# Folding two linear attention mixtures into one map each, and turning edge flags as bfloat16

**Profiler page.** How to read it: one execution, slowest core, us unless ns; L and a number is a source line. 1 busy time by engine, 2 the same in 40 slices (tenths; PEclk the granted TensorE clock), 3 DMA queues, 4 the chain that set the end, 5 groups by cost and what they waited for, 6 DMA issues and landing times. The chain is left out here.

```text
span 2341.9 us, 36095 instructions
## 1 busy us (share of the span) xinstructions
PE 1713.4 (73%) x9958; PEld 1423.9 (61%) x9958; DVE 1251.8 (53%) x3643; ACT 588.6 (25%) x1948; POOL 1067.5 (46%) x1066
## 2 busy tenths in 40 slices
PE   3367877788778976999355556677788883689991
PEld 3244556577666566999344545566667772589991
DVE  6345677554466665122485546456667678642213
ACT  3122222123222531332122111223222223113330
POOL 0466666664562001555104766557656553025550
PEclk9677898898899965999777778888989897569996
DMA  5433333332231043676613333223322220447766
GB/s 101 140 88 91 83 86 83 87 80 62 69 82 28 0 135 115 213 216 207 153 32 88 82 91 89 74 78 84 80 70 77 73 66 0 146 122 214 209 205 173
DMA packets 157985, 244.24 MB, mean 104 GB/s; under 512 B 53354, under 2 KB 95853, under 8 KB 157543
## 3 DMA queue, kind: packets, MB, share of 16 engines
q0 software_dynamic: 48384, 134.19, 20.9%
q1 hardware_dynamic: 107290, 106.27, 16.1%
q10 hardware_dynamic: 2124, 1.54, 0.3%
HBM read 210.48 MB, written 31.21 MB: 103 GB/s over the span
## 5 line engine op out<-in xcount | busy, mean ns | idle before, releaser
L701 POOL DMA_INDIRECT es_rows<-table,eall x784 | 822.2, 1049 | 680.7 <-SPq L690 268.5
L780 ACT ACTIVATE es_oneT<-bank 125x512 bf16<-125x512 f32 x244 | 145.7, 597 | 944.3 <-remote 457.9
L719 PE MATMUL bank<-es_rows,es_won 128*125 x976 | 284.5, 441 | 39.0 <-DVE es_won L832 28.5
L719 PE MATMUL bank<-es_msg,es_one 128*125 128x264 f32 x976 | 271.1, 426 | 35.0 <-DVE es_msg L835 25.1
L719 PEld LDWEIGHTS bank<-es_rows,es_won 128*125 128x125 f32 x976 | 200.6, 216 | 77.9 <-issue 45.2
L719 PEld LDWEIGHTS bank<-es_msg,es_one 128*125 128x125 f32 x976 | 192.2, 207 | 77.4 <-DVE es_msg L835 32.3
L727 PEld LDWEIGHTS bank<-es_stage,es_oneT 125*128 125x128 bf16 x976 | 57.9, 101 | 282.4 <-ACT es_oneT L780 170.3
L727 PE MATMUL bank<-es_stage,es_oneT 125*128 125x6 bf16 (+1 forms) x976 | 65.1, 179 | 220.1 <-ACT es_oneT L780 152.4
L1371 DVE TENSOR_TENSOR ffn_shared<-bank,ffn_b2s 128x256 f32<-128x256 f32 x112 | 47.6, 425 | 331.5 <-issue 175.4
L825 DVE TENSOR_TENSOR es_one<-nodes,ends 128x500 bf16 (+1 forms) x244 | 166.0, 680 | 109.7 <-issue 109.7
L835 DVE TENSOR_TENSOR es_msg<-es_rows,es_msg 128x1024 f32<-128x1024 f32 x122 | 148.8, 1220 | 137.5 <-ACT es_msg L770 104.8
(11 more groups left out here) (390 smaller groups left out, 2697.6 us busy)
## 6 DMA issues: line engine op xcount, KB each, us to landing
ffn_w<-in_L_ffn_W SPq DMA_DIRECT2D x112, 512.0 KB
es_rows<-table,eall POOLq DMA_INDIRECT x784
ffn_w<-yrows SPq DMA_DIRECT2D x20, 560.0 KB
ffn_w<-in_L_ffn_W SPq DMA_DIRECT2D x2, 4096.0 KB
xrows<-acc SPq DMA_DIRECT2D x10, 560.0 KB
table<-acc SPq DMA_DIRECT2D x5, 577.5 KB
table<-acc SPq DMA_DIRECT2D x5, 564.4 KB
out_x<-xs SPq DMA_DIRECT2D x5, 560.0 KB
```

What stands on the lines that cost most here:

```text
L701: pool.indirect_dma_start(rows[:, q % R, w, :], None, m.table[H], bass.IndirectOffsetOnAxis(ap=m.eall[:, at:at + 1], axis=0)).then_inc(gat ...
L719: ins = pe.matmul(sum_banks[p % 2][0:P, 0:W], left, right, start=(w == 0), stop=(w == BW - 1))
L780: a.activation(oneT[:, p % 2, :], turn_bank[0:P, :], ACT.Copy).then_inc(kept, 1)
```

**Starting point.**

| what | before |
|---|---|
| time, median of 3 (us) | 2349.79 |
| lowest and highest (us) | 2346.93, 2361.58 |
| profiled execution, time / span (us) | 2343.65 / 2341.9 |
| mean granted PE clock (share of full) | 0.842 |
| PE busy (us, share) | 1713.4 (73%) |
| PE weight loads busy | 1423.9 (61%) |
| DVE busy | 1251.8 (53%) |
| ACT busy | 588.6 (25%) |
| POOL busy | 1067.5 (46%) |
| first edge sums, first to last mark of flags (us from start) | about 93 to 755 |
| second edge sums | about 1278 to 1957 |

**Computes.**

```python
# layer 0 mixture (8 heads of 32)
qkv = (x @ w_qkv + b_qkv).reshape(B, HW, HEADS, 3 * HEADC).transpose(0, 2, 1, 3)
q, k, v = jnp.split(qkv, 3, axis=-1)
k = _ln(k, kln_g, kln_b)
v = _ln(v, vln_g, vln_b)
kv = jnp.einsum('bhnd,bhne->bhde', k, v) / HW
out = jnp.einsum('bhnd,bhde->bhne', q, kv)          # heads joined to 256 features
ret = out + bias                                     # bias is x
h = jax.nn.gelu(ret @ w1 + b1, approximate=False)
return h @ w2 + b2 + bias
# layer 1 mixture
q, k, v = (qkv[:, :, 0], qkv[:, :, 1], qkv[:, :, 2])  # qkv = x @ Wqkv
k = jax.nn.softmax(k, axis=1)                        # over the nodes
context = jnp.einsum('bnhd,bnhv->bhdv', k, v)
out = jnp.einsum('bnhd,bhdv->bnhv', q, context).reshape(b, n, c)
return out * gate @ Wproj + bproj
# both graph attentions end in sums over edges
msg = ft[src] * alpha[:, :, None]
out = jax.ops.segment_sum(msg, dst, num_segments=n)
```

**Change tried.** Layer 0: the first mixture is linear in its input up to the gelu, so q weight, head matrix and w1 are multiplied once into one 256x256 matrix (added to w1, with a bias column), and each tile then has one product. Layer 1: values are no longer computed per tile; the exponentiated keys, scaled by the tile's reciprocal deviation, are summed against the rows of the residual stream itself, the mean is taken off the sums, and they are multiplied with the value weight once; query weight and head matrix are also multiplied once, so that a tile has one product instead of two. In the second edge sums the float32 flags (0 or 1) are read as the upper bfloat16 half of each word and multiplied with a bfloat16 identity.

```diff
-                        if H == 1:
-                            ins = pe.matmul(at, one[:, p % O, w, :], ident[:, :], start=True, stop=True)
-                        else:
-                            ins = pe.transpose(at, one[:, p % O, w, :], m.ident[:, :])
+                        flags = one[:, p % O, w, :] if H == 1 else upper(one[:, p % O, w, :])
+                        ins = pe.matmul(at, flags, ident[:, :], start=True, stop=True)
...
# Mix0
-    QUERIES = KEYS + 59
+    FOLD = CLOSE + 4
+    HIDDEN = FOLD + 6
-    def query(self, i, late=0):
-        return due(i - late, self.QUERIES, 6, 5)
+    def hide(self, i, late=0):
+        return due(i - late, self.HIDDEN, 1, 1)
     def output(self, i, late=0):
-        return due(i - late, self.QUERIES + 35, 4, 5)
+        return due(i - late, self.HIDDEN + 18, 1, 1)
...
-            for o in range(KD):
                 for k in range(KD):
-                    ins = pe.matmul(m.bank[7][:, o * 128:o * 128 + P], m.w1[:, k, o * 128:(o + 1) * 128], self.ret[:, s, k, :],
...
-            for k in range(KD):
-                ins = pe.matmul(total[:, k * 128:k * 128 + P], m.kv[:, k, :], self.qT[:, s, k, :], start=True, stop=True)
...
-                    ins = pe.matmul(m.bank[4][:, o * 128:o * 128 + P], m.wq[:, k, o * 128:(o + 1) * 128], m.xT[:, k, tile_cols(t)],
+                    ins = pe.matmul(total[:, o * 128:o * 128 + P], m.w1[:, k, o * 128:(o + 1) * 128], m.xT[:, k, tile_cols(t)],
                                     start=(k == 0), stop=(k == KD - 1))
...
+        if i == self.FOLD + 2:
+            pe.wait_ge(self.biased, NT)
+            pe.wait_ge(self.flat, 1)
+            for k in range(KD):
+                ins = pe.matmul(m.bank[4][:, k * D:(k + 1) * D], self.kvT[:, k, :], m.w1[:, k, :], start=True, stop=True)
+            ins.then_inc(self.joined, 1)
+        if i == self.FOLD + 4:
+            pe.wait_ge(self.jkept, 1)
+            for b in range(KD):
                 for k in range(KD):
+                    pe.matmul(m.bank[7][:, b * D:(b + 1) * D], m.wq[:, k, b * 128:(b + 1) * 128], self.after[:, k, :],
+                              start=(k == 0), stop=(k == KD - 1))
...
# Mix1
-    OUT = CLOSE + 2
+    FOLD = CLOSE + 2
+    OUT = FOLD + 8
     def output(self, i, late=0):
-        return due(i - late, self.OUT, 9, 5)
+        return due(i - late, self.OUT, 8, 5)
...
-                ins = pe.matmul(total[:, k * 128:(k + 1) * 128], self.ek[:, s, k * 128:(k + 1) * 128], self.vv[:, s, k * 128:(k + 1) * 128],
+                ins = pe.matmul(total[:, k * D:(k + 1) * D], self.ek[:, s, k * 128:(k + 1) * 128], m.xs[:, t, :],
                                 start=False, stop=False, skip_group_check=True)
...
-            for k in range(KD):
-                ins = pe.matmul(m.bank[7][0:P, 0:D], m.xT[:, k, tile_cols(t)], m.wqkv[:, k, 2 * D:3 * D], start=(k == 0), stop=(k == KD - 1))
...
-            for k in range(KD):
-                ins = pe.matmul(total[:, k * 128:k * 128 + P], m.kv[:, k, :], self.qT[:, s, k, :], start=True, stop=True)
-            ins.then_inc(self.mixed, 1)
...
-            a.activation(self.ek[:, s, :], m.bank[4][0:P, 0:D], ACT.Copy)
-            a.activation(self.vv[:, s, :], m.bank[7][0:P, 0:D], ACT.Copy).then_inc(self.ekept, 1)
+            a.activation(self.ek[:, s, :], m.bank[4][0:P, 0:D], ACT.Copy, scale=m.rstd[:, t:t + 1]).then_inc(self.ekept, 1)
...
-            a.activation(self.qT[:, s, :, :], by_feature(m.bank[4]), ACT.Copy)
...
+def upper(flags):
+
+    return flags.bitcast(BF16).rearrange("p (n x) -> p n x", x=2)[:, :, 1]
```

More of the change, by code:

```diff
@@ L1616, in tensor @@
                 pe.wait_ge(self.centred, 3)
+            if t == 1:
+                pe.wait_ge(self.qkept, 1)
             if t >= 2:
@@ L1640, in tensor @@
[L1640 to L1645, removed]
-            for k in range(KD):
-                ins = pe.matmul(total[:, k * 128:k * 128 + P], m.kv[:, k, :], self.qT[:, s, k, :], start=True, stop=True)
-            ins.then_inc(self.mixed, 1)
+        if i == 2:
+            pe.wait_ge(self.split, 1)
+            for k in range(KD):
+                for b in range(KD):
+                    at = k * D + b * 128
+                    ins = pe.transpose(m.bank[7][:, at:at + 128], m.wq[:, b, k * 128:(k + 1) * 128], m.ident[:, :])
+            ins.then_inc(self.qturned, 1)
@@ new lines, in tensor @@
+        if i == self.FOLD:
+            pe.wait_ge(self.mixer, 1)
+            for k in range(KD):
+                ins = pe.transpose(m.bank[7][:, k * 128:(k + 1) * 128], m.kv[:, k, :], m.ident[:, :])
+            ins.then_inc(self.flipped, 1)
+        if i == self.FOLD + 2:
+            pe.wait_ge(self.biased, NT)
+            pe.wait_ge(self.flat, 1)
+            for k in range(KD):
+                ins = pe.matmul(m.bank[4][:, k * D:(k + 1) * D], self.kvT[:, k, :], m.w1[:, k, :], start=True, stop=True)
+            ins.then_inc(self.joined, 1)
@@ new lines, in tensor @@
+        if i == self.FOLD + 4:
+            pe.wait_ge(self.jkept, 1)
+            for b in range(KD):
+                for k in range(KD):
+                    pe.matmul(m.bank[7][:, b * D:(b + 1) * D], m.wq[:, k, b * 128:(b + 1) * 128], self.after[:, k, :],
+                              start=(k == 0), stop=(k == KD - 1))
+            for b in range(KD):
+                for k in range(KD):
+                    ins = pe.matmul(total[:, b:b + 1], self.after[:, k, b * 128:(b + 1) * 128], m.bq[:, k:k + 1],
+                                    start=(k == 0), stop=(k == KD - 1))
+            ins.then_inc(self.mapped, 1)
@@ L1655, in tensor @@
             ins.then_inc(self.out, 1)
-        for t in self.query(i):
+        for t in self.hide(i):
             if t == 0:
[L1658 to L1661, removed]
+                pe.wait_ge(self.ready, 2)
+            else:
+                pe.wait_ge(self.hkept, t)
             for o in range(KD):
                 for k in range(KD):
-                    ins = pe.matmul(m.bank[4][:, o * 128:o * 128 + P], m.wq[:, k, o * 128:(o + 1) * 128], m.xT[:, k, tile_cols(t)],
+                    ins = pe.matmul(total[:, o * 128:o * 128 + P], m.w1[:, k, o * 128:(o + 1) * 128], m.xT[:, k, tile_cols(t)],
                                     start=(k == 0), stop=(k == KD - 1))
-            ins.then_inc(self.queried, 1)
+            ins.then_inc(self.hidden, 1)
         for b in range(KD):
@@ L1689, in scalar @@
             a.activation(sq[:, t % 2, :].rearrange("p (j n) -> p j n", j=4), self.kv[0:P, t % self.KV, :, 0:128], ACT.Square).then_inc(self.squared, 1)
[L1690 to L1694, removed]
-            for k in range(KD):
-                ins = a.activation(self.qT[:, s, k, :], m.bank[4][:, k * 128:k * 128 + P], ACT.Identity, bias=m.bq[:, k:k + 1])
-            ins.then_inc(self.qkept, 1)
-        for t in self.query(i, 5):
+        if i == 3:
+            a.wait_ge(self.qturned, 1)
+            a.activation(m.wq[:, :, :].rearrange("p k n -> p (k n)"), m.bank[7][:, :], ACT.Copy).then_inc(self.qkept, 1)
+        if i == self.FOLD + 1:
+            a.wait_ge(self.flipped, 1)
+            a.activation(self.kvT[:, :, :].rearrange("p k n -> p (k n)"), m.bank[7][:, 0:D], ACT.Copy).then_inc(self.flat, 1)
+        if i == self.FOLD + 3:
+            a.wait_ge(self.joined, 1)
+            a.activation(self.after[:, :, :].rearrange("p k n -> p (k n)"), m.bank[4][:, :], ACT.Copy).then_inc(self.jkept, 1)
+        for t in self.hide(i, 1):
             a.wait_ge(self.hidden, t + 1)
-            a.activation(m.xT[:, :, tile_cols(t)], by_feature(m.bank[7]), ACT.Copy).then_inc(self.hkept, 1)
-        for late, lo, hi in ((22, 0, self.BENT), (34, self.BENT, NT)):
-            if i == self.QUERIES + late:
+            a.activation(m.xT[:, :, tile_cols(t)], by_feature(m.bank[5]), ACT.Copy).then_inc(self.hkept, 1)
+        for late, lo, hi in ((self.BENT + 1, 0, self.BENT), (NT + 1, self.BENT, NT)):
+            if i == self.HIDDEN + late:
                 a.wait_ge(self.hkept, hi)
@@ L1765, in vector @@
             self.mixing(v)
[L1766 to L1770, removed]
+        if i == self.FOLD + 5:
+            v.wait_ge(self.mapped, 1)
+            w1 = m.w1[:, :, :].rearrange("p k n -> p (k n)")
+            v.tensor_tensor(w1, w1, m.bank[7][:, :], ALU.add).then_inc(self.ready, 1)
+            v.tensor_tensor(m.b1[:, :], m.b1[:, :], m.bank[5][:, 0:KD], ALU.add).then_inc(self.ready, 1)
         for t in self.output(i, 1):
@@ L1830, in __init__ @@
         by_tile = [sb(f"slots{i}", [128, 2, D]) for i in range(3)]
-        self.ekT, self.qT = [by_tile[0][:, :, 0:KD * P].rearrange("p s (k n) -> p s k n", k=KD) for _ in range(2)]
-        self.ek, self.vv = by_tile[1][0:P, :, :], by_tile[2][0:P, :, :]
-        self.eg, self.goT = [by_tile[i][:, :, 0:KD * P].rearrange("p s (k n) -> p s k n", k=KD) for i in (1, 2)]
+        self.ekT, self.goT = [by_tile[0][:, :, 0:KD * P].rearrange("p s (k n) -> p s k n", k=KD) for _ in range(2)]
```

(91 more changed lines are left out.)

30 lines of the change are left out of this document (11 added, 19 removed).

**Forecast.** PE, the fullest engine, was taken to pace the edge-sum stages: of about 105 us net PE work saved, part of the flag saving was lost and 60% of the rest let through, 60 us, giving 2290 us, range 2250 to 2332.

**After the run.** The edit hardly moved the run time (+0.43%).

The changed kernel takes 2362.05 us (median of 42 runs) against 2349.84 us for the kernel before in the same comparison (42 runs). The ratio is 1.0043, with a 95% interval from 1.0026 to 1.0061: about 10 us slower, where 60 us faster was forecast. This ratio and all that follow are worked out from executions in the faster of the chip's two states, and differ by up to 0.3% from the quotients of the medians, as here, where that quotient is 1.0052.

A forecast was written before the change was run, and what follows sets the result against it.

The forecast's parts named there:

- PE is the fullest engine, so most PE work taken out of an iteration should shorten it.: Mixture stretches of both edge-sum stages: PE busy 36 to 43 us of 50, so most PE work removed should shorten iterations.
- PE work falls by about 105 us.: Both edge-sum stages: 126 us of PE work removed, less 10 for wider context sums and another 10 for folding products.
- POOL waited for a slot only 268 us: that is the ceiling.: Both edge-sum stages: POOL's 268 us of waiting for free slots caps the gain; 392 gathers need about 530 us per stage.
- The chained folding steps may cost a few us of waits, which the 60% covers.: The chained folding steps: a few us of waits, counted as covered by the share of PE saving let through.
- the 60%: Share of the PE saving let through to the end, apart from the flag saving lost in layer 1's key tiles: 60 us.
- The layer 0 folding: Layer 0 mixture in the edge sums: PE loses query products, 28.8 us, and head products, 17.7 us.
- The flags: Flags turned in bfloat16: 86.6 to 54.1 us, 32.5 us less PE work; about a quarter of 32 us lost in key tiles.
- The rival: Edge-sum steps paced by gathers and latency round PE, ACT and DVE; nothing gained, about 2355 us; within 1% 0.13, slower 0.04.
- The folding chain: Part of the rival: the chained folding steps stall both loops, so nothing is gained and the kernel ends at about 2355 us.

**Why the prediction was wrong.**

**Main cause.** The edge-sum stages were not paced by PE's work, so the work that the change takes off PE had almost nothing to give. Their length hangs on the row gathers, with which PE's signals reach the other engines late. Two runs show it. With half of four product groups left out, 60 us of PE work by busy time and nothing else altered, the kernel took 2387.73 us against 2382.28 (ratio 1.002, interval 0.9987 to 1.0053). With three of four gathers left out from the ninth block on and all other work in place, it took 2088.56 us (ratio 0.878), 290 us less. On top of the gain that did not come, the layer 1 folding added a wait, which makes the result slower and not level: with DVE's gated product moved one iteration earlier, the full change went from a ratio of 1.0043 to 0.9944.

**"PE is the fullest engine, so most PE work taken out of an iteration should shorten it."** This is the step that failed. The rows were right (36 to 43 of 50 us busy), but busy time was read as a limit. In a ring of engines that hand each step round, an engine at 80% waits in the other 20%, and part of its 80% is run at the lower clock: the granted clock of the two stages was 0.83 and 0.85 with all gathers and 0.93 and 0.94 with a quarter of them, on the same chip and with the same products. In the kernel after, with less to do, the sums of weighted rows in the second edge sums, the same 976 instructions as before, took 287.3 us of busy time against 271.1, and the granted clock over the whole execution fell from 0.842 to 0.827. Less work does not always do this: with the layer 1 folding alone the same sums took 268.7 us. The product groups left out by half cost 60 us by their rows and lowered the busy time by 25 us against a like kernel on the same chip. The Trainium skill, "TensorE: Matmul & The Clock Gate", section "HAM oscillation — how this bites in real kernels", tells of a loop whose waits for data put PE back to its lower clock each time round. The trace of the kernel after agrees in one such place: before a stretch of 4 us in which it records PE as idle, PE was granted the full 2.4 GHz, behind it 1.2 GHz, and four products of the same line took 1.11 us before and 2.05 us behind. No run here isolates what this costs in all.

```profile
1825.50:1832.60 7.10, 7.10 (x49) 5.59 (x46) 6.06 (x18) 0.96 (x3) 5.58 (x6) 1.00 0.37 87
1836.50:1838.80 2.30, 2.21 (x8) 1.30 (x8) 1.53 (x3) 0.76 (x5) 0.00 (x0) 0.50 0.06 22
```

**"PE work falls by about 105 us."** The count of the work was about right: the turn of the flags fell by 28 us (86.6 + 54.1 to 112.6), layer 0's products by 48 (28.8 + 17.7, and 32.8 to 30.9 for the one left), layer 1's by 33 (29.3 + 16.6, less 13 for the wider context sums), some 109 us in all before the folding's own products, forecast at 10. By the profile PE's busy time fell by 48 us only, since products that stay were slower, as above.

**"POOL waited for a slot only 268 us: that is the ceiling."** The prediction saw the gathers and priced them as 392 issues of 1.35 us, 530 us to a stage of 652 or 680, and so as a limit not yet reached. It took the issue for the whole price. With three of four gathers gone from the ninth block on the stages took 523 and 543 us; with all of them, 652 and 680. Neither 530 us of issue nor the 523 to 543 us that the other work took with few gathers is as long as the stage: the two hinder each other. It is not that rows came late: in the kernel before, SyncE, which passes the landings on to DVE, waited for them 4 times, 19 us in all:

```profile
SPq L687 <- DMA es_rows<-table,eall: 6.7, 1, 6.7
SPq L687 <- DMA es_rows<-table,eall: 12.4, 3, 7.2
```

(The first line is of the first edge sums, the second of the second.) What the trace shows is that ACT waits for turned flags whose signal comes late. Timeline of the kernel after (start, us, engine and line): the turn and the sums behind it are recorded from 1830.37 us on, and the copy of the turned flags starts 5 us after the turn's recorded end:

```profile
1830.37 0.40 PE L738 MATMUL bank<-es_ident,es_one 128*125 128x128 bf16 x4
...
1830.60 2.00 PE L719 MATMUL bank<-es_msg,es_one 128*125 128x264 f32 x8
...
1835.91 0.60 ACT L778 ACTIVATE es_oneT<-bank 125x512 bf16<-125x512 f32 x1 [8.15 <-issue]
```

The trace has no signal for this turn, so the view calls the wait "issue". It does have PE's signals around it: the query product before the turn and the sums behind it are recorded to end at 1830.53 and 1832.60 us and signalled at 1833.78 and 1836.66 us, 3 and 4 us late, so it is PE's side that is late and not ACT's.

Over all 244 turns of a trace, take the time from the turn's recorded end (or the end of ACT's instruction before the copy, if later) to the start of the copy, where it is over 1 us:

| kernel | late copies | us in all |
|---|---|---|
| before | 72 | 337 |
| after | 86 | 390 |
| with the added identity tile only | 75 | 381 |
| half of four product groups left out | 88 | 425 |
| a quarter of the gathers | 5 | 55 |

The last three ran on one chip. The late copies that went with the gathers are worth 326 us, of the size of the 290 us that the kernel gained, and the five that stayed all lie in the first 36 us of a stage, while or just after this kernel issues, in a row, the 32 gathers of the first eight blocks, which are all in place. With products left out the late time grew by 44 us, so most of what 60 us of products gave up came back as waits (one trace each). The Trainium skill, "Perfetto Trace Analysis", section "Tensor Engine Instruction (MATMUL, LD_WEIGHTS)", says that the profiler only estimates a matmul's end and that the semaphore follows the write's acknowledgement, so a recorded end is not the moment of the signal. Why the gap grows to several us under gathers stays open: whether POOL's issue or the DMA engines' traffic causes it was not tried apart, as the run removed both.

**"The chained folding steps may cost a few us of waits, which the 60% covers."** The waits that cost were elsewhere. The copy of the query to SBUF was taken out with the head product, and with it the slack: PE now writes a tile's query product into the PSUM bank that DVE reads for the gated product of the tile before, and may not start until DVE has read it. DVE does so in its iteration after next, and with eight iterations to five tiles two tiles in five follow at once. PE waited 47.9 us in 12 such places, and the 43 steps of the output part took 246.2 us against 210.4. In the layer 1 folding alone the wait was 38.9 us and the kernel 0.85% slower (1.0051 to 1.0119); with the gated product early the wait was under 1 us and the kernel 0.3% slower (0.9997 to 1.0063).

**The layer 0 folding** did what was forecast in kind and not in size: alone it took 0.5% off (0.9915 to 0.9985), 12 us, and added no such wait.

**The flags.** The prediction drew about 14 us from them (60% of three quarters of 32 us). Alone they made the kernel 0.63% slower (1.0026 to 1.01), and turning them twice, with PE's work back near that of float32, changed nothing that can be measured (1.0054). So PE's lower clock is not shown to be the reason. The added identity tile and its copy alone gave 1.0034 (1.0004 to 1.0064). Why a kernel with less work is slower by half a per cent remains open.

**The rival.** The prediction named the right one, steps paced by gathers and by the latency round the engines, at 2355 us, and gave 0.17 to it and all else that is not faster by over 1%. The folding chain that it blamed for a loss was not the cause. The three parts alone (-0.50%, +0.85%, +0.63%) add up to +0.98%, with an uncertainty of about 0.6%; together they gave +0.43%.

**What to carry to other kernels.**

A busy share of 75 to 85% does not make an engine the limit of a loop in which several engines take turns. Before rebuilding its work, leave some of it out, and leave some of each rival's out too: two runs of a few edited lines would have priced PE's work at nothing and 540 of the gathers at 290 us. When a folding removes a copy out of PSUM, look at who now holds the bank, and at how many iterations later it lets go.

**What the runs showed of the hardware that was not expected.**

Gathers cost the other engines time, though rows were hardly ever late (19 us of waits in both stages) and POOL itself waited 268 us for free slots: 784 of them cut to 244 took 290 us off, though PE, DVE and ACT had the same instructions, and single operations on DVE did not change (the weighing of messages took 1220 ns before and 1214 ns with a quarter of the gathers). The time shows as signals of PE that come 3 to 5 us and more behind the recorded end: 72 late copies of turned flags with all gathers, 5 with a third of them. Less work on PE can leave its busy time nearly as it was: with 60 us of products left out 25 us of busy time were gone, and the granted clock of the second stage was 0.82 instead of 0.85. And a small edit that alters no step of the loop may move such a kernel by some tenths of a per cent, as the identity tile seems to have done (1.0034, 1.0004 to 1.0064), so a gain of that size needs the edit itself isolated.
